# Expert tiles in a two-tile loop whose steps stay shifted across loop bodies, with two slots and a separate request for each layer's weights

**Profiler page.** One profiled execution on the slowest core, in us unless ns is written; L12 is line 12 of the kernel. 1 busy time (PEld: TensorE's weight loads), 2 busy tenths in 40 slices (PEclk: granted clock), 3 DMA queues, 4 the chain that ended last, 5 costly groups with the idle time before them and its releaser, 6 DMA issues. The chain is left out here.

```text
span 2523.1 us, 33710 instructions
## 1 busy us (share of the span) xinstructions
PE 1872.0 (74%) x9039; PEld 1389.8 (55%) x9039; DVE 1415.1 (56%) x4261; ACT 441.3 (17%) x1052; POOL 1044.4 (41%) x1051
## 2 busy tenths in 40 slices
PE   5288788778878777784538875699999972999930
PEld 4144444444444444443327763499999861888830
DVE  6366666666666666665741117788888572000027
ACT  2000000000000000000313324333333200222210
POOL 1677777777777777750440017100000035000045
PEclk9688888888888888886569996699999975999975
DMA  6455555555555555542235643491000024566623
GB/s 196 107 146 153 152 149 150 146 149 150 150 149 149 150 148 151 152 121 81 76 120 184 212 137 89 161 342 47 0 0 0 18 57 150 189 201 200 204 76 102
DMA packets 280623, 335.12 MB, mean 133 GB/s; under 512 B 66634, under 2 KB 238914, under 8 KB 280427
## 3 DMA queue, kind: packets, MB, share of 16 engines
q1 hardware_dynamic: 206100, 175.34, 23.1%
q0 software_dynamic: 49824, 135.05, 19.4%
q10 hardware_dynamic: 24646, 24.17, 2.9%
HBM read 219.62 MB, written 115.22 MB: 133 GB/s over the span
## 5 line engine op out<-in xcount | busy, mean ns | idle before, releaser
L506 POOL DMA_INDIRECT f_buf<-ftab,scol x806 | 797.1, 989 | 288.6 <-issue 245.2
L616 PE MATMUL ps<-f_buf,f_hot_e 128*128 128x265 f32 x1632 | 383.4, 392 | 7.5 <-DVE f_buf L770 7.5
L616 PEld LDWEIGHTS ps<-f_buf,f_hot_e 128*128 128x128 f32 x1632 | 316.5, 195 | 78.8 <-DVE f_buf L770 17.1
L900 PE MATMUL ps<-nb_parts,g_counts 128*120 128x256 bf16 x2550 | 306.5, 273 | 0.0
L900 PEld LDWEIGHTS ps<-nb_parts,g_counts 128*120 128x120 bf16 x2550 | 283.5, 133 | 1.9
L770 DVE TENSOR_TENSOR f_buf<-f_buf,ps 128x1024 f32<-128x1024 f32 x204 | 235.4, 1217 | 17.7 <-ACT ps L654 17.7
L595 PE MATMUL ps<-f_diag,f_ones 128*128 128x512 f32 x204 | 164.5, 954 | 96.5 <-DVE f_diag L734 96.5
L996 DVE TENSOR_SCALAR g_cell_hot<-nb_table,g_now 128x250 bf16<-128x250 int16 x816 | 230.2, 282 | 0.0
L586 PE MATMUL ps<-ident,f_left 128*128 128x512 f32 x204 | 138.9, 818 | 111.6 <-ACT f_left L645 111.5
L995 DVE TENSOR_SCALAR g_src_hot<-nb_table,g_now 128x128 bf16<-128x128 int16 x816 | 202.1, 248 | 28.6 <-PE ps L891 28.2
L1627 DVE TENSOR_TENSOR y_y<-ps,y_obias 128x256 f32<-128x256 f32 x72 | 27.2, 420 | 287.7 <-PE ps L1576 287.7
(11 more groups left out here) (447 smaller groups left out, 2569.0 us busy)
## 6 DMA issues: line engine op xcount, KB each, us to landing
y_wts<-in_L_ffn_w_dram SPq DMA_DIRECT2D x72, 512.0 KB, 5.9
xs<-zero_rows SPq DMA_DIRECT2D x33, 1024.0 KB, 11.2
x_wts<-in_L_ffn_expert_w_dram SPq DMA_DIRECT2D x84, 256.0 KB, 4.3
xs<-zero_rows SPq DMA_DIRECT2D x51, 400.0 KB, 4.4
f_buf<-ftab,scol POOLq DMA_INDIRECT x806, 2.9
ys<-zero_rows SPq DMA_DIRECT2D x51, 224.0 KB, 4.9
y_xr<-xs SPq DMA_DIRECT2D x36, 256.0 KB, 2.8
ys<-y_y ACTq DMA_DIRECT2D x36, 256.0 KB, 5.4
```

The lines of the kernel that those rows point to most:

```text
L506: nc.gpsimd.indirect_dma_start(out=buf[u][:, j, :], out_offset=None, in_=s.ftab, in_offset=bass.IndirectOffsetOnAxis(ap=s.scol[:, b * CB + ...
L616: last = nc.tensor.matmul(acc, hot_e[b.side][:, j, :], buf[b.slot][:, j, :], start=j == 0, stop=j == CB - 1)
L900: last = nc.tensor.matmul(acc[b.side], counts[b.side][:, t, :], s.parts[:, t, n, :], start=t == 0 and n == 0, stop=t == NT - 1 and n == PA ...
```

**Old kernel.**

| | before |
|---|---|
| median of 3 runs (lowest to highest) | 2518.11 us (2518.0 to 2522.53) |
| the profiled execution: time, span | 2525.01 us, 2523.1 us |
| PE busy over the span | 1872.0 us (74%) |
| ACT, DVE, POOL busy | 441.3, 1415.1, 1044.4 us |
| DMA, mean over the span | 133 GB/s |
| first mixture's expert loop, PE's first to last instruction | 1308.05 to 1500.56 us |
| second mixture's expert loop | 2138.43 to 2421.77 us |

**Reference program.**

```python
def _L0_ffn_ref(features, ...):          # 6 experts, D = H = 256, top 2
    h1 = relu(einsum('bsd,edh->bseh', features, expert_w1) + expert_b1)
    h2 = relu(einsum('bseh,ehf->bsef', h1, expert_w2) + expert_b2)
    expert_out = einsum('bsef,efo->bseo', h2, expert_w3) + expert_b3
    sel = take_along_axis(expert_out, top_i[:, :, :, None], axis=2)
    return sum(sel * routing_weights[..., None], axis=2)

def _L1_ffn_ref(x, ...):                 # 16 experts, D = 256, F = 512, top 2
    topk_vals, topk_idx = top_k(x @ gate_w + gate_b, 2)
    h = relu(einsum('bsh,ehf->bsef', x, w1) + b1)
    expert_out = einsum('bsef,efh->bseh', h, w2) + b2
    moe = sum(softmax(topk_vals)[..., None] * sel, axis=2)
    return layernorm(x + moe) * gamma + beta

x = x + gnn0(layernorm(x)); x = x + L0_ffn(layernorm(x))
x = x + gnn1(layernorm(x)); x = x + L1_ffn(layernorm(x))
```

**Change tried.**

`SL` stays for other stages, and the experts get `ES` = 2: two tiles in a loop body and two slots of `xr`, `wts` and `y`. A new helper, `across`, writes out the first turns ahead of the loop and the last ones behind it, so that in the loop every turn holds all steps and the shift between them runs on from body to body. The tail behind the loop has `tail_bodies` bodies' tiles: two for the four steps of `x_`, one for the three of `y_`. The tile count is rounded up to a multiple of two, not four. SP uses the same helper: rows are asked for when `turn` has read the slot, and each layer's weights when that layer's matmuls have; each layer has a semaphore of its own for each slot. In `route` only the first two tiles' weights are loaded ahead. DVE writes two numbers for the loops (`looped`) where it wrote one.

```diff
+ES = 2
@@ route
-            for u in range(SL):
+            for u in range(ES):
                 e = sp.value_load(expert[0:1, u:u + 1], ...)
-                load_weights(sp, s, m, e, early.wts[u], early.rows_in[u])
+                for k in range(len(m.hidden) + 1):
+                    load_weights(sp, s, m, k, e, early, u)
...
-                nc.vector.tensor_copy(tiles[:], begins[0:1, X:X + 1])
+                for k in range(2):
+                    nc.vector.tensor_scalar(looped[:, k:k + 1], begins[0:1, X:X + 1], float(ES - 1 - ES * (tail_bodies(len(m.hidden) + 2) + k)), None, ALU.add)
@@ run_experts, SP
-            with sp.Fori(0, bodies(sp) - 1) as b:
-                for u in range(SL):
-                    i = b * SL + (SL + u)
-                    e = sp.value_load(expert[0:1, bass.ds(i, 1)], ...)
-                    frm = load_rows(u, i)
-                    sp.wait_ge(out_sum, OPEN + b * SL + u + 1)
-                    sp.dma_start(xr[u][:], frm).then_inc(rows_in[u], 16)
-                    load_weights(sp, s, m, e, wts[u], rows_in[u])
+            def next_rows(t):
+                frm = first_row(t.at(ES))
+                sp.wait_ge(e_turned, t.count())
+                sp.dma_start(xr[t.u][:], frm).then_inc(rows_in[t.u], 16)
+            def next_weights(k):
+                def step(t):
+                    e = sp.value_load(expert[0:1, t.at(ES)], ...)
+                    sp.wait_ge(hid_sum[k] if k < L else out_sum, t.count())
+                    load_weights(sp, s, m, k, e, early, t.u)
+                return step
+            across(sp, ..., [next_rows] + [next_weights(k) for k in range(L + 1)])
@@ run_experts, PE (ACT likewise: take, activate, store)
-                    pe.wait_ge(rows_in[u], b * n_in + n_in)
+                pe.wait_ge(rows_in[t.u], t.body() * 16 + 16)
...
+                    pe.wait_ge(weights_in[k][t.u], t.body() * 16 + 16)
...
-                in_turn(SL, [turn] + [hidden(k, ...) for k in range(L)] + [output])
+            across(pe, bodies(pe), [turn] + [hidden(k, ...) for k in range(L)] + [output])
@@ new
+def across(eng, bodies, steps):
+    ahead = len(steps) - 1
+    end = tail_bodies(len(steps)) * ES
+    for turn in range(ahead):
+        for lag, step in enumerate(steps[:turn + 1]):
+            step(Tile(0, turn - lag))
+    with eng.Fori(0, bodies) as b:
+        for u in range(ES):
+            for lag, step in enumerate(steps):
+                step(Tile(b, u + ahead - lag))
+    for n in range(ahead, end + ahead):
+        for lag, step in enumerate(steps):
+            if n - lag < end:
+                step(Tile(bodies, n - lag))
```

More of the change, by code:

```diff
@@ L1069, in load_biases, with load_weights, route @@
                 sp.dma_start(early.bias[k][:, :, f], s.ins[bname][:, f * 128:(f + 1) * 128].rearrange("x p -> p x")).then_inc(early.e_consts, 16)
[L1072 to L1081, removed]
+def load_weights(sp, s, m, k, e, early, u):
+    layers = [(name, n * 128, kc) for name, _, n, kc in m.hidden] + [(m.out, D, m.out_chunks)]
+    at = sum(n * kc for _, n, kc in layers[:k])
+    name, n, kc = layers[k]
+    frm = s.ins[name][bass.ds(e, 1)].rearrange("x (c k) n -> k (x c) n", k=128)
+    sp.dma_start(early.wts[u][:, at:at + kc * n].rearrange("p (c n) -> p c n", c=kc), frm).then_inc(early.weights_in[k][u], 16)
+def route(nc, s, m, second, w12, posy, expert, start, looped, early):
     X = m.experts
@@ L1481, in _, with run_experts @@
             move_places()
-def run_experts(nc, s, m, second, expert, start, tiles, early):
+def run_experts(nc, s, m, second, expert, start, looped, early):
     X, H = m.experts, m.hidden
@@ L1499, in run_experts @@
         n_consts = 16 * (1 + sum(n for _, _, n, _ in H))
-        n_in = 16 * (2 + L)
         ps = s.ps
@@ L1541, in _ @@
         def _(pe):
-            with pe.Fori(0, bodies(pe)) as b:
-                i = b * SL
-                def turn(u):
-                    pe.wait_ge(rows_in[u], b * n_in + n_in)
[L1547 to L1581, removed]
@@ new lines, in output @@
+            def output(t):
+                pe.wait_ge(weights_in[L][t.u], t.body() * 16 + 16)
+                pe.wait_ge(hid_ready[L - 1], t.count())
+                pe.wait_ge(y_ready, t.count(2))
+                at = m.width - m.out_chunks * D
+                for z in range(TH):
+                    for c in range(m.out_chunks):
+                        last = nc.tensor.matmul(out_ps[t.u][:, z, :], h[L - 1][t.u][:, c, z * 128:(z + 1) * 128], wts[t.u][:, at + c * D:at + (c + 1) * D],
+                                                start=c == 0, stop=c == m.out_chunks - 1)
+                last.then_inc(out_sum, 1)
@@ L1583, in _ @@
+            starts = np.cumsum([0] + [n * kc * 128 for _, _, n, kc in H])
+            across(pe, bodies(pe), [turn] + [hidden(k, int(starts[k])) for k in range(L)] + [output])
         @block.scalar
         def _(act):
-            act.wait_ge(e_consts, n_consts)
[L1586 to L1610, removed]
@@ L1611, in _, with take, activate, step @@
-            stored = bodies(act) * 16 + 16
-            for u in range(SL):
+            def take(t):
+                act.wait_ge(e_turned, t.count())
+                act.wait_ge(hid_sum[0], t.count(2))
+                nc.scalar.copy(eT[t.u][:], xT_ps[t.u]).then_inc(eT_ready, 1)
+            def activate(k):
+                def step(t):
+                    e = act.value_load(expert[0:1, t.at()], min_val=0, max_val=X - 1)
+                    act.wait_ge(hid_sum[k], t.count())
+                    act.wait_ge(hid_sum[k + 1] if k + 1 < L else out_sum, t.count(2))
+                    for f in range(H[k][2]):
+                        last = nc.scalar.activation(h[k][t.u][:, f, :], hid[k][t.u][:, f, :], ACT.Relu,
+                                                    bias=bias[k][:, bass.ds(e, 1), f:f + 1].rearrange("p x f -> p (x f)"))
+                    last.then_inc(hid_ready[k], 1)
+                return step
@@ L1613, in _, with store @@
+            def store(t):
+                act.wait_ge(y_ready, t.count())
+                act.dma_start(s.ys[t.rows(), :].rearrange("(z p) d -> p z d", p=128), y[t.u][:]).then_inc(y_out[t.u], 16)
+            act.wait_ge(e_consts, n_consts)
+            whole = bodies(act)
+            across(act, whole, [take] + [activate(k) for k in range(L)] + [store])
+            stored = whole * 16 + 16 * (tail + 1)
+            for u in range(ES):
                 act.wait_ge(y_out[u], stored)
```

80 lines of the change are left out of this document (59 added, 21 removed).

**Estimate beforehand.** PE was taken to bound the second mixture but for one hole a body, with several small holes in the first. Gains of 30.6 (second) and 16.4 us (first) sum to 47.0, giving 2471 us; range 2457 to 2490.

**Effect.** Change in run time: -2.5%.

| | before | after | ratio after/before, 95% interval |
|---|---|---|---|
| median of four runs (lowest to highest) | 2518.06 us (2517.0 to 2522.53) | 2456.42 us (2452.63 to 2462.7) | 0.9753 [0.9736, 0.9771] |
| the profiled execution: time, span | 2525.01, 2523.1 us | 2457.5, 2455.7 us | |
| loop of the first mixture | 192.51 us | 163.02 us | predicted 176.1, dense case 165.8 |
| loop of the second mixture | 283.34 us | 253.33 us | predicted 252.8 |

The kernel is 61.6 us faster by the medians; the forecast was 47.0, and 2456.4 lies 0.6 us under the range. The loops give 29.5 and 30.0 us, together 59.5. The remaining 2 us are less than the rest of the program differs from run to run: span less loops is 2047.2 us in the profile of before, 2039.4 in that of after, and between 2039 and 2050 in those of the experiments, with no order that follows the loops.

A forecast was written before the change was run, and what follows sets the result against it.

The forecast's parts named there:

- dense case: First mixture's loop with PE never waiting: 28 x 5.62 + 8.4 = 165.8 us, 26.7 less than before.
- the first body's excess: Second mixture: first body's 32.25 us against 29.40 for four dense turns; 2.9 us, low clock at first, kept.
- 14.7 us for two tiles: Second mixture: 36 tiles worked through, 34 real; rounding to two removes two dense turns, 14.7 us.
- the holes of ACT's copy: Second mixture: PE waits for ACT's copy where a body begins; the shift running on removes 8 x 1.99 = 15.9 us.
- two slots as good as free: Second mixture: two weight slots leave 11.2 us from asking to use, so loads stay hidden with 4 us to spare.
- rival 1: First mixture: SP keeps up, reads near 0.28 us; total gain 57.3 us, kernel 2461 us; chance 0.27.
- the price of a request on SP: First mixture: taken as 1.50 us, between 1.13 and 1.59 (worst 1.98); SP needs 6.3 us a tile against PE's 5.62.
- the pairs of tiles in which SP was late before: First mixture: six pairs, mean 2.24 us from one tile's DMAs to the next's first; gave 1.59 us a request.
- The start of the first loop: First mixture's first body: 10.1 us over dense turns from slow clock and a 4.00 us stop; about 1.7 less, so 8.4.
- About 22 tiles count: First mixture: SP late by 0.68 us a tile only after PE's stop until 1332; about 22 tiles, 15.0 us.
- a lead of 4.7 us: First mixture: SP starts 4.7 us ahead on weights, so of 15.0 us late only 10.3 are given back.
- PE's added register steps and branches: Both loops: costed at nothing, hidden by PE's queue; if not, 0.1 us at 214 steps, 21 us; 2492 us, chance 0.04.

**Why the prediction was right or wrong.**

- **Second mixture: right.** 252.8 us predicted, 253.33 measured, and each term by itself: the first body's excess (253.33 - 34 x 7.35 = 3.4 us, 2.9 said), 14.7 us for two tiles (14.7 in the run that only undoes the rounding), the holes of ACT's copy (282.17 with the shift running out, 266.79 without: 15.4 against 15.9), two slots as good as free.
- **First mixture: rival 1 came true, not the forecast.** The step that failed is the price of a request on SP, "I take 1.50 us, nearer the loop's own rows". It is 1.29. With that the prediction's own formula gives 4 x 1.29 + 0.3 = 5.46 us a tile (5.41 measured), under 5.62, and PE stays dense. The mechanism was right: the run that reads twice makes SP the bound. The size was off, by 0.21 us a request, and it lay across the point where SP decides. So 10.3 us were taken back that stayed won.
- **Why 1.50 was too much.** It came from the pairs of tiles in which SP was late before. These stand at a body's edge, beside ACT's stores, and so hold long reads: 92 of 114 reads of before lie within 2.6 us of a store. The twelve reads of the six pairs take 0.62 us in the mean, those of the turn shown above 0.28; with 0.28 the prediction's working from the pairs gives 1.25 us and not 1.59. "I put that spread down to transfers under way" was half right: it is transfers, but the stores alone, not the rows and weights that I counted on to stay "as dense" (shown in the second mixture; that it is so in the first is taken over from there). Requests spread over the turn leave the stores' neighbourhood: 50 of 114 reads over 0.4 us became 34 of 198.
- **The start of the first loop: mis-sized, 8.4 us against 5.7** (163.02 - 28 x 5.62). Idle time is 2.27 us, where 4.00 - 1.7 = 2.3 was said. The rest goes with the slow clock, 6.1 us in the prediction and 3.4 measured: the granted clock is 0.87 over the first 23.56 us and then 1.00, where it was 0.80 over 32.57. These 2.7 us carried the time below the dense case's 2461 and, with noise, under the range.
- **Two terms that did not come to be used fit.** "About 22 tiles count" for a late SP, with a lead of 4.7 us. In the run that reads twice, 42.0 us lost and 4.7 of lead, at 7.78 - 5.62 = 2.16 us a tile, are 21.6 tiles. The run tests the two only together.
- **What was costed at nothing was nothing:** PE's added register steps and branches (dense at every edge), two tiles' weights ahead (PE waits for no weights in either loop). The second number that DVE writes, 0.3 us in all, is too little to be seen.

The Trainium skill (DMA: Bandwidth & Descriptors, section Latency and other measured facts) states a floor of some 600 ns for a `tensor_load`. By an estimate from that figure, 0.33 us above the 0.27 measured here, a request would take 1.6 us and SP would be the bound. The trace does not agree: SP's register reads from SBUF go down to 263 ns, and the measurement decides.

**What to carry to other kernels.**

Letting the shift run on across loop bodies is worth the hole at each edge times the number of bodies; splitting requests is worth something where the shift runs out, or (argued, not tried) where there are only two slots, and takes time on the queue that issues. Price a queue's request from places like those where it will stand, not from the late ones: here the late pairs stood beside stores, and their reads took twice as long. Where a price decides which engine is the bound, and the bounds on it lie on both sides of that point, the two cases deserve nearly equal chances.

**What was not expected of the hardware.**

- **A store lengthens a register read.** SP's reads of one number from SBUF take 0.27 us; within 2.6 us of ACT's issue of a 256 KB store out of SBUF they take up to 1.16 us in the kernel before and 0.94 in the changed one. With 2 rows to store none takes over 0.36. It is not the whole time of the store: the changed kernel's stores in the second mixture land 4.1 us after their issue in the median. Why was not tried.
- **A hole can cost more than its idle time.** In the kernel before with short stores, PE idles at a body's edge of the second mixture, a little longer than before, and then runs slower. PE's timeline there and ACT's store ahead of it, then tables by stretch of the 4 us behind the hole, that kernel and (with its store) the kernel before:

```profile
2173.28 0.58 ACTq L1610 DMA_DIRECT2D ys<-y_y  x1
...
2175.00 5.41 PE L1565 MATMUL ps<-y_eT,y_wts 128*128 128x256 f32 x16 [1.92 <-ACT y_eT L1594]
```
```profile
2176.00:2180.00 4.00, 4.00 (x14) 3.31 (x13) 0.00 (x0) 0.00 (x0) 0.00 (x0) 0.67 0.52 172
...
2140.57:2432.93 292.36, 277.17 (x1296) 240.71 (x1296) 26.47 (x70) 75.83 (x180) 0.00 (x0) 0.96 0.44 146
```
```profile
2171.91 0.45 ACTq L1608 DMA_DIRECT2D ys<-y_y  x1
...
2174.00:2178.00 4.00, 4.00 (x22) 3.53 (x21) 0.00 (x0) 0.67 (x2) 0.00 (x0) 1.00 1.00 330
```

The granted clock is 0.67 behind the hole, a mean of the two levels of 1.2 and 2.4 GHz, where it stayed 1.00 before; 16 matmuls take 5.41 us and not 3.72. Behind five of the loop's eight such holes it is so, at 1.7 us each: 8.4 of the 9.0 us. The idle time before them is 1.89 to 1.92 us against 1.68 to 1.76, because the short store's issue, ahead of the copy, takes ACT 0.58 us and not 0.38 to 0.45. Whether the longer hole or something else lowered the clock stays open: behind three of the holes it stayed at 1.00. The kernel before has met the same in the first mixture, in the body of the earlier trace rows, behind holes of 1.32 and 0.34 us, where eight matmuls took 3.38 us and not 1.99:

```profile
1395.59 3.38 PE L1565 MATMUL ps<-x_eT,x_wts 128*128 128x256 f32 x8 [0.34 <-ACT x_eT L1592]
```

A loop without holes does not meet the question.
